# Reordering the opening of an adaLN transformer block: who normalises, which projections come first, and which engine does the late side products

## The chip, the cores and the metric

One Trainium2 chip, all 8 cores. Each core computes one batch element of the block by itself; nothing is exchanged between cores. The metric is the device time of the slowest core in microseconds (us).

## The reference, cut to what matters

Per batch element: x is 512 tokens by 512 features, 8 heads of 64, feed-forward width 1408.

```python
mod = silu(c) @ wmod                       # 512 -> 6*512: sa, ca, ga, sb, cb, gb
ga, gb = sign(.) * max(|.|, 0.25)
h = layernorm(x) * (1 + ca) + sa
q, k, v = h @ Wq + bq, h @ Wk + bk, h @ Wv + bv
w = softmax(q @ k.T / sqrt(64))            # per head
x = x + ga * ((w @ v) @ Wo + bo)
h = layernorm(x) * (1 + cb) + sb
x = x + gb * ffn(h)                        # silu(gate) * up, then down; int32 weights with scales
```

Everything is wanted at float32 accuracy, so each large product is done in three parts with a high and a low half of each operand (high x high, high x low, low x high), in the matmul format fp32r.

## The kernel before, in words

Every engine runs a list of instructions written by hand; semaphores tie them. There is no scheduler: an engine's order is the order of the calls in its block. The stages that matter here:

**Loads (SyncE).** One hardware queue, in this order: `small`, the four token tiles of x, the modulation weights SA and CA in two halves each, Wq, Wk, Wv in two halves each, bv, then GA, SB, CB, GB (1 MB each), and between them the copies that spread q and k of the pairs of heads 1 to 3 over partitions (`spread_q`, `spread_k`).

**First layer norm.** VectorE takes the moments, GpSimd the power -0.5, VectorE one Newton step (`inv_std`), and GpSimd writes the normalised tiles xn (L1614). TensorE turns them (`turn_norm`, L658, 16 transposes of 128x128) into the banks SC[2], SC[3], TB[0], TB[1].

**Modulation.** silu(c) @ wmod is done per kind as a sum over four row blocks (`first_mod_product` for SA and CA and `mod_product` for CB and GB on VectorE; `mod_scaled` on ScalarE plus `mod_added` on GpSimd for GA and SB), then four one-column matmuls against ones (`mod_columns`, L523). ScalarE adds the 1 to CA (L974) and computes h32 = xn * (1+ca) + sa from the banks (L979). VectorE rounds h32 to hT_hi (L1296); hT_lo = h32 - hT_hi is done half on GpSimd (L1624), half on VectorE (L1301). The three parts of the projections are W_hi x hT_hi, W_lo x hT_hi, W_hi x hT_lo.

**Projections and first heads.** Projections are taken in pairs of heads: 12 matmuls of 512 columns for a pair's q or k (`first_projection`, `project`, L513), and 12 for each token tile of v (`values`, L589). TensorE's order is q0, k0, v0, q1, scores of head 0, v1, k1, q2, v2, v3, scores of head 1, then the loop over the heads. `keep_warm` issues transposes of the identity that nobody reads (L631: 60, 6, 17, 4 and 9 of them).

**Heads.** Per head and key block j: ScalarE takes exp (L923), GpSimd divides the rows by their sum (`divide`, L1548), TensorE turns (`turn`, L563), ScalarE writes the high half (L929), VectorE the low half (L1224), TensorE multiplies with v (L572, L573). Between them TensorE fills in k2, q3 and k3 (`fill`). GpSimd also multiplies Wo by the gate (`scale_wo`, L1568), and later takes the feed-forward tiles.

## Time and profile before

| | us |
|---|---|
| median of 3 runs (lowest to highest) | 204.13 (204.01 to 204.62) |
| the profiled execution, own time | 204.29 |
| its span on the slowest core (core 2) | 202.5 |
| spans of the eight cores | 198.8 to 202.5 |
| PE busy | 184.6 (91%) |
| DVE / ACT / POOL busy | 137.9 / 120.8 / 85.4 |

PE is TensorE's matmuls, DVE VectorE, ACT ScalarE, POOL GpSimd, SP SyncE. All times of the trace are us from the start of core 2's span unless another core is named. "PEclk" is the clock granted to TensorE as a share of 2.4 GHz, so 0.50 is 1.2 GHz. The own time of the execution is 1.8 us above the span, and 0.16 us above the median.

### The profile page before, as it was taken

The page shows a single profiled execution, that of the slowest core. Times are in us where ns is not written, and L with a number is a line of the kernel's source. Part 1 is how long each engine was busy: PE and PEld are TensorE (multiplying, and loading weights), DVE is VectorE, ACT ScalarE, POOL GpSimd, SP SyncE. Part 2 cuts the span into 40 slices and gives each one's busy share as a digit, 9 for nine tenths or more (in the row PEclk, how much of TensorE's full clock was granted, in tenths as well). Part 3 has the DMA queues.
Part 4 walks back from the last instruction along what each step waited for, and adds up shares of the span by engine and source line. Part 5 has one row for each costly group of instructions (what it writes and reads, how often), then busy time and mean ns, then how long its engine had stood idle before and what let it go on. Part 6 is the DMA issues. An engine that isn't in the chain of part 4 may idle for free.

```text
span 202.5 us, 2784 instructions; the slowest of 8 cores (198.8 to 202.5 us)
## 1 busy us (share of the span) xinstructions
PE 184.6 (91%) x994; PEld 153.4 (76%) x994; DVE 137.9 (68%) x246; ACT 120.8 (60%) x226; POOL 85.4 (42%) x84
## 2 busy tenths in 40 slices
PE   6939879999999999898999998999999999999950
PEld 6939768888888788576666776689998788889920
DVE  1688598687789968499797757978634544345560
ACT  3000758875266968999999696756578565414210
POOL 5159520659034697677698891312000000000150
PEclk9985969999999999999999999999999999999995
DMA  5999999231286479769997000000000000000022
GB/s 102 272 343 307 346 320 300 89 72 36 65 194 254 100 185 265 217 142 283 330 318 297 0 3 2 2 0 0 3 0 2 0 3 0 0 0 3 0 108 108
DMA packets 10898, 25.68 MB, mean 127 GB/s; under 512 B 1280, under 2 KB 1280, under 8 KB 10880
## 3 DMA queue, kind: packets, MB, share of 16 engines
q1 hardware_dynamic: 10880, 25.45, 42.3%
q8 instruction: 10, 0.16, 0.4%
q14 instruction: 8, 0.07, 0.1%
HBM read 20.47 MB, written 1.05 MB: 106 GB/s over the span
## 4 chain that ended last, share of the span: by engine, by line
PE 52%; DVE 17%; ACT 16%; issue 5%; DMA 4%; POOL 3%; SPq 1%; POOLq 1%; DVEq 0%; ACTq 0%
PE banks L513 11%; PE banks L814 10%; PE banks L589 5%; PE banks L563 5%; DMA wmod_stage<-wmod 4%; ACT square_out L961 3%; PE banks L549 3%; PE banks L835 2%; PE banks L550 2%; ACT pr L923 2%; PE banks L841 2%; ACT w_ff L968 2%; PE banks L572 2%; DVE g L1472 2%; PE banks L523 2%
## 5 line engine op out<-in xcount | busy, mean ns | idle before, releaser
L1548 POOL TENSOR_TENSOR pr<-pr,rinv 128x512 f32<-128x512 f32 x30 | 32.1, 1093 | 19.6 <-DVE rinv L1220 19.3
L814 PE MATMUL banks<-h_lo,w_ff 128*128 128x256 f32 (+1 forms) x136 | 26.2, 315 | 0.4 <-DVE h_lo L1422 0.4
L814 PE MATMUL banks<-h_hi,w_ff 128*128 128x256 f32 (+1 forms) x136 | 26.2, 315 | 0.1
L1658 POOL TENSOR_TENSOR xr<-xr,t 128x512 f32<-128x512 f32 x3 | 3.8, 1285 | 51.5 <-DVE t L1459 51.5
L923 ACT ACTIVATE pr<-banks,negmax 128x512 f32<-128x512 f32 x32 | 22.0, 696 | 3.3 <-DVE negmax L1215 3.2
L1224 DVE TENSOR_TENSOR pt_lo<-banks,pt_hi 128x512 fp32r<-128x512 f32 x32 | 20.9, 682 | 4.3 <-ACT pt_hi L929 4.3
L814 PEld LDWEIGHTS banks<-h_hi,w_ff 128*128 128x128 f32 x136 | 21.1, 190 | 2.8 <-issue 0.5
L814 PEld LDWEIGHTS banks<-h_lo,w_ff 128*128 128x128 f32 x136 | 20.7, 190 | 2.2 <-DVE h_lo L1422 0.6
L929 ACT ACTIVATE pt_hi<-banks 128x512 fp32r<-128x512 f32 x32 | 18.7, 606 | 5.1 <-PE banks L563 5.1
L1469 DVE SCALAR_TENSOR_TENSOR a_sb<-tanh_sb,banks 128x256 f32<-128x256 f32 (+1 forms) x17 | 8.5, 499 | 18.0 <-ACT tanh_sb L1090 17.6
L563 PEld LDWEIGHTS banks<-ident,pr 128*128 128x128 f32 x128 | 14.3, 140 | 7.0 <-DVE pt_lo L1224 5.1
L1106 ACT ACTIVATE g_hi<-g 128x256 fp32r<-128x256 f32 (+1 forms) x17 | 8.2, 480 | 19.1 <-DVE g L1472 19.1
L1215 DVE TENSOR_REDUCE negmax<-banks 128x2 f32<-128x1024 f32 x16 | 19.2, 1209 | 0.1
L563 PE MATMUL banks<-ident,pr 128*128 128x128 f32 x128 | 17.9, 277 | 1.1 <-DVE pt_lo L1224 0.8
L961 ACT ACTIVATE square_out<-w_raw 128x1536 bf16<-128x1536 int32 x11 | 16.3, 1479 | 0.2
L631 PE MATMUL banks<-ident 128*128 128x128 f32 x96 | 14.3, 316 | 1.7 <-POOL ident L1532 1.7
L631 PEld LDWEIGHTS banks<-ident 128*128 128x128 f32 x96 | 13.6, 168 | 1.8 <-POOL ident L1532 1.7
L549 PE MATMUL banks<-kt,qt 128*128 128x512 f32 x32 | 13.6, 426 | 1.3 <-ACT pr L923 1.2
L1090 ACT ACTIVATE tanh_sb<-banks,sg_half 128x256 f32<-128x256 f32 (+1 forms) x17 | 9.0, 529 | 8.8 <-PE banks L814 8.8
L1480 DVE TENSOR_TENSOR g_lo<-g,g_hi 128x256 fp32r<-128x256 f32 (+1 forms) x17 | 8.5, 502 | 8.3 <-ACT g_hi L1106 8.3
L835 PE MATMUL banks<-w_ff,g_hi 128*128 128x512 f32 x44 | 13.4, 401 | 0.3 <-ACT g_hi L1106 0.2
L572 PE MATMUL banks<-pt_hi,v_sb 128*128 128x512 f32 x32 | 13.5, 422 | 0.0
(153 smaller groups left out, 405.6 us busy)
## 6 DMA issues: line engine op xcount, KB each, us to landing
w_raw<-w_ffn SPq DMA_DIRECT2D x11, 768.0 KB, 10.6
wmod_stage<-wmod SPq DMA_DIRECT2D x4, 1024.0 KB, 14.6
wmod_stage<-wmod SPq DMA_DIRECT2D x4, 512.0 KB, 8.7
kt<-k_hi SPq DMA_DIRECT2D x12, 128.0 KB, 2.3
xr<-x SPq DMA_DIRECT2D x4, 256.0 KB, 4.8
wq_stage<-w_q SPq DMA_DIRECT2D x2, 512.0 KB, 11.6
wk_stage<-w_k SPq DMA_DIRECT2D x2, 512.0 KB, 13.4
wv_stage<-w_v SPq DMA_DIRECT2D x2, 512.0 KB, 13.9
```

The lines of the kernel that those rows point to most:

```text
L513: mm = pe.matmul(bank, lhs, rhs, start=(i == 0), stop=(i == 3 * KT - 1))
L549: pe.matmul(SC[st], qt[:, pb, w, rows], kt[:, pb, w, :], start=True, stop=False)
L563: mm = pe.transpose(TB[n % 2][:, st * P:(st + 1) * P], pr[:, h % 2, st, j * P:(j + 1) * P], ident[:, :])
L572: pe.matmul(pv_bank(h), lhs, pt_hi[:, j, :], start=(j == 0), stop=False)
L631: pe.transpose(PVB[:, 0:P], ident[:, :], ident[:, :])
L814: mm = pe.matmul(bank, lhs, (h2_lo if part == 1 else h2_hi)[:, k, t0:t1], start=(n == 0), stop=(n == KT * parts - 1))
L923: act.activation(pr[:, h % 2, st, :], SC[st], ACT.Exp, bias=negmax[:, h % 2, st:st + 1], scale=1.0, accum_out=ssum[:, h % 2, st:st + 1]).t ...
L929: act.activation(pt_hi[:, j, :], TB[n % 2], ACT.Copy).then_inc(pt_hi_done, 1)
L961: act.activation(square_out[:, :, :], w_raw[m][:, :, :], ACT.Square, accum_out=squares[:, m:m + 1])\
L1215: dve.tensor_reduce(negmax[:, h % 2, st:st + 2], psum[:, st:st + 2, :], AXX, ALU.max, negate=True)\
L1224: dve.tensor_tensor(pt_lo[:, j, :], TB[turn_pos(h, j) % 2], pt_hi[:, j, :].bitcast(F32), ALU.subtract).then_inc(pt_lo_done, 1)
L1548: pool.tensor_tensor(row_, row_, rinv[:, h % 2, st:st + 1].to_broadcast([P, S]), ALU.mult)\
```

## The change

- xn: tile 0 on VectorE right after the Newton step, tiles 1 to 3 on ScalarE; none on GpSimd.
- CA is loaded in three pieces. VectorE sums only row blocks 0 to 2; block 3 goes to TensorE as a matmul against silu(c) in the same bank (`scale_columns`).
- hT_hi is written by ScalarE straight from the banks. h32 is computed again from the banks by VectorE (blocks 0 to 2) and ScalarE (block 3), and all of hT_lo is on VectorE.
- Wq_hi: first half on VectorE, second half on GpSimd in two pieces.
- TensorE: 72 filler transposes at the start and none later. q of pairs 0, 1 and 2 together (`first_queries`), with W_lo last, then k0, k1, v0, v1, scores of head 0, v2, v3, scores of head 1. The banks PVB, SC[1] and SC[0] hold q1, q2 and k0.
- Head 0 is divided on VectorE (`divide_first`).
- GB's products move from VectorE to ScalarE (scaled, inside head 0) and GpSimd (added, in head 1); SB's additions on GpSimd move behind the divisions of head 1. CB stays on VectorE, in two parts, the second inside the start of head 0.
- SyncE issues `spread_q(1)` ahead of CB and GB.

```diff
-WARM_START, WARM_TURNS, WARM_NORM, WARM_FEATURES = 60, 6, 17, (0, 4, 9, 0)
+WARM_START, WARM_TURNS, WARM_SCALES, WARM_NORM = 72, 0, 0, 0
+MADE = [(0, 0), (1, 0), (2, 0), (0, 1), (1, 1), (2, 1), (3, 0), (3, 1)]
+TAKEN = [(0, 0), (1, 0), (0, 1), (2, 0), (1, 1), (2, 1), (3, 0), (3, 1)]
...
+        PJ_BANKS = {(1, 0): PVB, (2, 0): SC[1], (0, 1): SC[0]}
...
             load_wmod(GA)
             load_wmod(SB)
+            spread_q(1)
             sp.wait_ge(norm_turned, KT)
             load_wmod(CB)
-            sp.wait_ge(h_lo_first, KT // 2)
-            sp.wait_ge(h_lo_last, KT // 2)
+            sp.wait_ge(h_lo_done, KT)
             load_wmod(GB)
-            spread_q(1)
             spread_k(1)
...
+            def first_queries():
+                for k in range(KT):
+                    pe.wait_ge(h_hi_done, k + 1)
+                    if k == 0:
+                        pe.wait_ge(w_hi_done[0], 1)
+                    if k >= KT // 2:
+                        pe.wait_ge(wq_hi_last, k - KT // 2 + 1)
+                    for pair in range(3):
+                        pe.matmul(pj_bank(pair, 0), W_hi[0][:, k, pair * P:(pair + 1) * P], hT_hi[:, k, :],
+                                  start=(k == 0), stop=False)
...
+            def scale_columns():
+                pe.wait_ge(ca_loaded[2], 16)
+                pe.wait_ge(silu_step, 3)
+                for f in range(KT):
+                    pe.matmul(PJ[:, f:f + 1], wmod_st[CA][:, KT - 1, f * P:(f + 1) * P],
+                              c_silu[:, KT - 1:KT], start=(f == 0), stop=False)
+                pe.wait_ge(mod_prod[CA], 1)
...
-            turn_norm(0)
+            for t in range(ST):
+                turn_norm(t)
...
             mod_columns([SA], SC[0], 0)
-            turn_norm(1)
-            turn_norm(2)
-            turn_norm(3)
-            keep_warm(WARM_TURNS)
-            mod_columns([CA], SC[1], 0)
-            keep_warm(WARM_NORM)
-            first_projection(0, 0)
-            first_projection(0, 1)
+            scale_columns()
+            first_queries()
+            first_keys(0)
+            first_keys(1)
             values(0)
-            first_projection(1, 0)
+            values(1)
             scores(0, range(ST))
-            values(1)
-            first_projection(1, 1)
-            first_projection(2, 0)
             values(2)
             values(3)
             scores(1, range(ST))
...
             act.wait_ge(const_ready, 1)
+            act.wait_ge(rstd_done, 1)
+            for t in range(1, ST):
+                act.activation(xn[:, t, :], xr[:, t, :], ACT.Identity, bias=shift[:, t:t + 1],
+                               scale=rstd[:, t:t + 1]).then_inc(ln_done, 1)
...
                 act.wait_ge(norm_turned, f + 1)
-                act.activation(h32[:, f, :], NORM_BANKS[f], ACT.Identity, bias=modc[:, SA, f:f + 1],
-                               scale=modc[:, CA, f:f + 1]).then_inc(h32_done, 1)
+                act.activation(hT_hi[:, f, :], NORM_BANKS[f], ACT.Identity, bias=modc[:, SA, f:f + 1],
+                               scale=modc[:, CA, f:f + 1]).then_inc(h_hi_done, 1)
...
+                if h == 0:
+                    mod_scaled(GB)
...
+            def divide_first(st0):
+                dve.wait_ge(rinv_done, st0 // 2 + 1)
+                for st in range(st0, st0 + 2):
+                    row_ = pr[:, 0, st, :]
+                    dve.tensor_scalar(row_, row_, rinv[:, 0, st:st + 1], None, ALU.mult).then_inc(p_first_done, 1)
...
-            pool.wait_ge(rstd_done, 1)
-            for t in range(ST):
-                pool.tensor_scalar(xn[:, t, :], xr[:, t, :], rstd[:, t:t + 1], shift[:, t:t + 1], ALU.mult, ALU.add)\
-                    .then_inc(ln_done, 1)
...
             mod_added(GA)
-            mod_added(SB)
-            for st in range(ST):
-                divide(0, st)
             for h in range(H):
                 if h < H - 1:
                     for st in range(ST if h + 1 < H - 1 else ST // 2):
                         divide(h + 1, st)
...
+                if h == 0:
+                    mod_added(SB)
+                if h == 1:
+                    mod_added(GB)
```

What the tables move is seen in the order of instructions. TensorE from the last column sums on; before (banks are PSUM, h and W the operands above):

```order
L523 MATMUL banks<-ones,wmod_stage_108 128x1 x3
L631 MATMUL banks<-ident 128x128 x17
L513 MATMUL banks<-hT_hi,Wq_hi 128x512 [waits w_q_hi_done,h_hi_done]
L631 MATMUL banks<-ident 128x128 x4
L513 MATMUL banks<-hT_hi,Wq_hi 128x512 [waits h_hi_done]
L631 MATMUL banks<-ident 128x128 x9
L513 MATMUL banks<-hT_hi,Wq_hi 128x512 [waits w_q_hi_done,h_hi_done]
L513 MATMUL banks<-hT_hi,Wq_hi 128x512 [waits h_hi_done]
L513 MATMUL banks<-hT_hi,Wq_lo 128x512 [waits w_q_lo_done]
```

and after:

```order
L706 MATMUL banks<-ones,wmod_stage_108 128x1 [waits mod1_prod]
L706 MATMUL banks<-ones,wmod_stage_108 128x1 x3
L657 MATMUL banks<-hT_hi,Wq_hi 128x512 [waits w_q_hi_done,h_hi_done]
L657 MATMUL banks<-hT_hi,Wq_hi 128x512 x2
L657 MATMUL banks<-hT_hi,Wq_hi 128x512 [waits h_hi_done]
L657 MATMUL banks<-hT_hi,Wq_hi 128x512 x2
L657 MATMUL banks<-hT_hi,Wq_hi 128x512 [waits wq_hi_last,h_hi_done]
L657 MATMUL banks<-hT_hi,Wq_hi 128x512 x2
```

Each block of features now feeds three matmuls instead of one, and no filler stands between them. GpSimd, from the additions for GA to the divisions of head 3; before (L1560 and L1562 are `mod_added`, L1548 `divide`, kinds 109, 110 and 112 are GA, SB and GB):

```order
L1560 TENSOR_TENSOR wmod_stage_109<-wmod_stage_109 128x1024 [waits mod2_part]
L1562 TENSOR_TENSOR wmod_stage_109<-wmod_stage_109 128x512 [waits mod2_part]
L1560 TENSOR_TENSOR wmod_stage_110<-wmod_stage_110 128x1024 [waits mod3_part]
L1562 TENSOR_TENSOR wmod_stage_110<-wmod_stage_110 128x512 [waits mod3_part]
L1548 TENSOR_TENSOR pr<-pr,rinv 128x512 [waits rinv_done]
L1548 TENSOR_TENSOR pr<-pr,rinv 128x512
```

and after, from the divisions of head 1:

```order
L1631 TENSOR_TENSOR pr<-pr,rinv 128x512 [waits rinv_done]
L1631 TENSOR_TENSOR pr<-pr,rinv 128x512
L1643 TENSOR_TENSOR wmod_stage_110<-wmod_stage_110 128x1024 [waits mod3_part]
L1645 TENSOR_TENSOR wmod_stage_110<-wmod_stage_110 128x512 [waits mod3_part]
L1631 TENSOR_TENSOR pr<-pr,rinv 128x512 [waits rinv_done]
L1631 TENSOR_TENSOR pr<-pr,rinv 128x512
L1631 TENSOR_TENSOR pr<-pr,rinv 128x512 [waits rinv_done]
L1631 TENSOR_TENSOR pr<-pr,rinv 128x512
L1643 TENSOR_TENSOR wmod_stage_112<-wmod_stage_112 128x1024 [waits mod5_part]
L1645 TENSOR_TENSOR wmod_stage_112<-wmod_stage_112 128x512 [waits mod5_part]
L1713 TENSOR_TENSOR bo_bc<-bo_bc,gate_a 128x512 [waits bo_loaded,gate_done]
```

The additions for SB now stand between the divisions of heads 1 and 2, those for GB between head 2's and the work on bo, Wo and head 3.

## Rows read from the trace of the kernel before

**Rows 1.** Stage: length, busy PE PEld DVE ACT POOL, PEclk, DMA share, GB/s.

```profile
56.38:82.00 25.62, 25.62 (x142) 21.46 (x141) 22.07 (x39) 19.56 (x44) 17.49 (x17) 1.00 0.75 202
```

**Rows 2.** Timeline of TensorE, dense stage: start, us, engine, line, out<-in, count.

```profile
30.96 1.09 PE L513 MATMUL banks<-hT_hi,Wk_hi 128*128 128x512 f32 x4
...
56.38 1.03 PE L563 MATMUL banks<-ident,pr 128*128 128x128 f32 x8
```

**Rows 3.** Timeline of the opening, columns as in rows 2, [idle before].

```profile
9.39 1.03 POOL L1542 TENSOR_TENSOR rstd<-veps,neg_half 128x4 f32<-128x4 f32 x1 [5.74 <-DVE veps L1125]
11.07 0.75 DVE L1151 SCALAR_TENSOR_TENSOR wmod_stage<-wmod_stage,c_silu 128x512 f32<-128x512 f32 x1
12.59 4.99 POOL L1614 TENSOR_SCALAR xn<-xr,rstd,shift 128x512 f32<-128x512 f32 x4 [2.17 <-DVE shift L1138]
14.78 3.34 DVE L1151 SCALAR_TENSOR_TENSOR wmod_stage<-wmod_stage,c_silu 128x512 f32<-128x512 f32 x3
20.18 0.95 PE L523 MATMUL banks<-ones,wmod_stage 128*128 128x1 f32 x8
21.23 0.26 ACT L974 ACTIVATE modc<-banks,ones 128x4 f32<-128x4 f32 x1 [18.30 <-PE banks L523]
21.53 2.79 ACT L979 ACTIVATE h<-banks,modc 128x512 f32<-128x512 f32 x4
22.86 1.27 POOL L1624 TENSOR_TENSOR hT_lo<-h,hT_hi 128x512 fp32r<-128x512 f32 x1 [1.67 <-DVE hT_hi L1296]
23.01 1.40 DVE L1296 CAST hT_hi<-h 128x512 fp32r<-128x512 f32 x1 [0.24 <-ACT h L979]
27.02 1.22 PE L513 MATMUL banks<-hT_hi,Wq_hi 128*128 128x512 f32 x2 [1.06 <-DVE hT_hi L1296]
```

**Rows 4.** Stretches of 1 us of the opening, columns as in rows 1.

```profile
13.00:14.00 1.00, 0.14 (x1) 0.15 (x2) 0.96 (x2) 0.00 (x0) 1.00 (x2) 0.66 1.02 285
20.00:21.00 1.00, 1.00 (x11) 1.00 (x10) 0.28 (x1) 0.00 (x0) 1.00 (x1) 0.93 0.99 371
27.00:28.00 1.00, 0.98 (x2) 0.88 (x3) 1.00 (x3) 1.00 (x2) 0.00 (x0) 0.50 1.06 354
30.00:31.00 1.00, 1.00 (x5) 0.78 (x5) 1.00 (x2) 0.00 (x0) 0.00 (x0) 0.81 0.90 270
```

**Rows 5.** Groups by line and form, first 60 us: busy, mean ns | idle before.

```profile
L1190 DVE SCALAR_TENSOR_TENSOR Wk_lo<-wk_stage,Wk_hi 128x1024 fp32r<-128x1024 f32 x2 | 2.3, 1209 | 0.0
L1301 DVE TENSOR_TENSOR hT_lo<-h,hT_hi 128x512 fp32r<-128x512 f32 x2 | 1.3, 678 | 0.0
L1147 DVE TENSOR_SCALAR wmod_stage<-wmod_stage,c_silu 128x512 f32<-128x512 f32 x2 | 1.0, 484 | 1.3 <-DMA wmod_stage<-wmod 1.3
L951 ACT ACTIVATE wmod_stage<-wmod_stage,c_silu 128x512 f32<-128x512 f32 x8 | 5.1, 712 | 0.0
```

**Rows 6.** Core 5's GpSimd, timeline: the wait for Wq.

```profile
19.98 1.05 POOL L1620 TENSOR_SCALAR Wq_hi<-wq_stage 128x1024 fp32r<-128x1024 f32 x1 [2.34 <-DMA wq_stage<-w_q]
```

**Rows 7.** Timeline of GpSimd, from GA's additions to head 3's divisions.

```profile
35.22 2.40 POOL L1560 TENSOR_TENSOR wmod_stage<-wmod_stage 128x1024 f32<-128x1024 f32 x1 [8.54 <-ACT wmod_stage L951]
37.69 1.30 POOL L1562 TENSOR_TENSOR wmod_stage<-wmod_stage 128x512 f32<-128x512 f32 x1
58.97 2.04 POOL L1548 TENSOR_TENSOR pr<-pr,rinv 128x512 f32<-128x512 f32 x2 [8.02 <-DVE rinv L1220]
67.57 4.04 POOL L1548 TENSOR_TENSOR pr<-pr,rinv 128x512 f32<-128x512 f32 x4 [3.55 <-DVE rinv L1220]
72.81 2.54 POOL L1568 TENSOR_TENSOR wo_stage<-wo_stage,gate_a 128x512 f32<-128x512 f32 x2
```

**Rows 8.** Timeline of ScalarE and TensorE, in heads 0 and 3.

```profile
62.93 1.09 ACT L929 ACTIVATE pt_hi<-banks 128x512 fp32r<-128x512 f32 x2 [1.92 <-PE banks L563]
...
81.72 1.03 PE L563 MATMUL banks<-ident,pr 128*128 128x128 f32 x8
...
84.54 0.61 ACT L929 ACTIVATE pt_hi<-banks 128x512 fp32r<-128x512 f32 x1
```

More of the change, by code:

```diff
@@ L273, in adaln_block @@
         scales_ready = sem("scales_ready")
-        mod_half_loaded = [[sem(f"mod{n}_half{i}_loaded") for i in range(2)] for n in (SA, CA)]
+        sa_loaded = [sem(f"sa_half{i}_loaded") for i in range(2)]
+        ca_loaded = [sem(f"ca_part{i}_loaded") for i in range(3)]
         mod_part = [sem(f"mod{n}_part") for n in range(KINDS)]
@@ L504, in step_of_projection @@
                 part, k = divmod(i, KT)
-                return ((0, 2, 1)[part] if pair == 0 and qk == 1 else part), k
+                return ((0, 2, 1)[part] if pair < 2 and qk == 1 else part), k
             def project(bank, pair, qk, steps=range(3 * KT)):
@@ L705, in _ @@
                 if h == 0:
-                    pe.wait_ge(pj_done, 4)
+                    pe.wait_ge(pj_done, taken(1, 0))
                     mod_columns([GA], PVB, 0)
@@ L1139, in inv_std, with first_mod_product @@
                     .then_inc(rstd_done, 1)
-            def first_mod_product(kind, i):
+            def first_mod_product(kind, ks, last):
                 w = wmod_st[kind]
-                dve.wait_ge(mod_half_loaded[kind][i], 16)
-                for k in range(i * KT // 2, (i + 1) * KT // 2):
+                for k in ks:
                     if k == 0:
@@ L1175, in _ @@
             add_eps(slice(0, ST))
+            inv_std(slice(0, ST), 0)
+            dve.wait_ge(newton_step, 3)
+            dve.tensor_scalar(xn[:, 0, :], xr[:, 0, :], mv[:, 0, 0:1], rstd[:, 0:1], ALU.subtract, ALU.mult)\
+                .then_inc(ln_first, 1)
             dve.wait_ge(silu_step, 3)
-            first_mod_product(SA, 0)
-            inv_std(slice(0, ST), 0)
-            first_mod_product(SA, 1)
-            first_mod_product(CA, 0)
-            first_mod_product(CA, 1)
+            for i in range(2):
+                dve.wait_ge(sa_loaded[i], 16)
+                first_mod_product(SA, range(2 * i, 2 * i + 2), KT - 1)
+            dve.wait_ge(ca_loaded[0], 16)
+            first_mod_product(CA, range(0, 2), KT - 2)
+            dve.wait_ge(ca_loaded[1], 16)
+            first_mod_product(CA, range(2, 3), KT - 2)
             def split_lo(w, i):
-                dve.wait_ge(w_hi_done[w], i + 1)
+                if w == 0 and i == 1:
+                    dve.wait_ge(wq_hi_last, 2)
+                else:
+                    dve.wait_ge(w_hi_done[w], i + 1)
                 if w == 3 and i == 0:
@@ L1324, in _ @@
             row_maxima(1, 2)
+            mod_product(CB, range(2, KT))
             for h in range(H):
```

195 lines of the change are left out of this document (112 added, 83 removed).

## The prediction

> **What bounds the kernel now.** I read the stages first, then TensorE's own timeline, then the opening in order of time. From 56.38, where head 0's first turn starts, to 82 TensorE is busy all the time while VectorE, ScalarE and GpSimd have 3.5, 6 and 8 us to spare [rows 1]. The stage ahead of it is the same: from the first matmul of k0 to that turn TensorE runs 112 matmuls of 512 columns (8 projections or value tiles of 12, and 16 for scores) in 56.38 - 30.96 = 25.42 us, 0.227 each, with no gap [rows 2]. So whatever lets the dense run start earlier moves everything behind it, as long as TensorE stays the last to be ready. Call T the start of head 0's first turn; before, T = 56.38.
>
> In the opening each step waits for the one before [rows 3]: the power ends at 10.42; VectorE is then still in the first half of SA's sum, to 11.82; xn starts on GpSimd at 12.59 and takes 4.99; CA's sum ends at 18.12; its column matmuls only run at 20.18 to 21.13, behind transposes and fillers; ScalarE adds the 1 and starts h32 at 21.53; VectorE rounds, and the third feature block's matmul is released at 27.02. TensorE's clock fell to 1.2 GHz during 13 to 14, after it had idled for want of xn, was back at 2.4 during 20 to 21, fell again at 27 after the idle microsecond ahead of it, and was back during 30 to 31 [rows 4].
>
> **The change, step by step (core 2).**
>
> Newton at once: from SA's first half to xn was 12.59 - 11.82 = 0.77, now counted from about 10.5, so rstd and shift stand at 11.3. VectorE's xn 0 is a tensor_scalar of 0.48 [rows 5] and ends at 11.8; ScalarE's three, at 0.7 each (as h32 [rows 3]), by 13.5. The 72 fillers end by about then, so turns cost nothing.
>
> The sums: SA is 0.48 + 3 x 0.75 = 2.7, to 14.5; CA's three blocks 0.48 + 2 x 0.75 = 2.0, to 16.5, against 18.12. The 0.75 is the step with GpSimd idle; the last three of CA took 3.34, 1.11 each, while GpSimd wrote xn [rows 3]. By the Trainium skill, "SBUF — State Buffer", section "Who interferes with whom", a VectorE instruction with two SBUF inputs and a GpSimd instruction that reads SBUF exclude each other for a whole instruction. The rounding at 23.01 agrees (1.40, ending after GpSimd's 1.27); the 1.11 of these sums does not, as whole exclusion next to instructions of 1.25 would double 0.75; the sum goes by the rows, and by the rule it would be 0.7 more where GpSimd's Wq half meets VectorE's hT_lo.
>
> Columns: 0.95 for four column matmuls, then 0.3 to the first feature block: 16.5 + 0.05 + 0.95 + 0.3 = 17.8, against 21.53. ScalarE now writes hT_hi itself, 0.70 a block: 18.5, 19.2, 19.9, 20.6. VectorE needs its half of Wq_hi first, about 0.95 from 16.6: hidden.
>
> Q of three pairs: 36 matmuls, 8.2 us, from 18.5 end at 26.7 if nothing stops them. VectorE's side: h32 is there at 20.5, hT_lo 4 x 0.65 to 23.1, Wq_lo 2 x 1.21 to 25.5 [rows 5], then six matmuls, 1.4: 26.9. The two agree, 26.9. Then the order of instructions has 124 - 36 = 88 matmuls before head 0's turn (both kernels have 124): 20.0. T = 46.9 at full clock. Covers, all thin: k1 needs q0's bank empty, VectorE gets there at 25.5 + 2.4 + 1.5 = 29.4 and TensorE at 29.6; if that cover goes, VectorE's lateness is paid 1:1. Head 0's scores end at about 40, exps (0.7 each) and VectorE's four divisions (0.48) and the first CB part (1.2) fit in the 5.4 of v2 and v3 plus 1.8 of scores. The second q spreading waits for SyncE, which no longer stands behind CB and GB; it lands about a microsecond before it is wanted.
>
> The clock is the term I can't read. TensorE has nothing but column matmuls from about 14 to 18.5, a longer thin stretch than the one ahead of 27, and no filler. I take one fall to 1.2 GHz inside Q, lasting as the one at 27 did, 3.4 us: 1.7 us of matmul lost, of which 0.25 was slack: +1.4. Ends: 0 (no fall), and 3.4 (a stretch of 6.9 as the first, all on Q). I take the one from the row at 27, since as there dense matmuls follow at once. **T = 48.3**, 8.1 earlier.
>
> Behind T two things are new. (a) VectorE does CB's last two steps, 1.5, at the start of head 0, ahead of head 1's reciprocals; head 1's first division on GpSimd started at T + 2.6 [rows 7], now at T + 3.8, and head 1's last ends at about T + 8.8 where its turn wanted it at T + 8.2: **+0.6**. ScalarE's four scalings for GB, 4 x 0.65 (0.71 with overlap [rows 5]), fit in its idle 1.9 at 61.0 to 62.9 [rows 8] but for 0.7, which VectorE's lateness covers. (b) GpSimd gets SB's and GB's additions, 2.40 + 1.30 each [rows 7], among the divisions. SB's falls in its idle 3.55 ahead of head 2: T + 8.8 + 3.7 = 12.5, divisions to T + 16.6, wanted at T + 17.2. GB's isn't hidden: to T + 20.3, bo to 21.6, Wo to 24.1, head 3's four divisions to T + 28.2; before, head 3's turn was at 81.72 = T + 25.3. That is 2.9 late; but its output was taken up by ScalarE only at 84.54, some 1.9 after it was there [rows 8]: **+0.9** on the path. Bounds: 0 if ScalarE's queue hides all of it, 2.9 if none. GA's additions, the changed banks and SyncE's order cost nothing as TensorE covers them; GB's load and sum stand ahead of the second feed-forward tile on SyncE, which is wanted tens of us later.
>
> Sum against the profiled execution's own 204.29: -8.1 + 0.6 + 0.9 = -6.6, so **197.7**; the median of the runs, 204.13, is 0.16 below that execution, which I leave inside the rounding.
>
> **The rivals.**
>
> *Little clock loss.* If the clock stays at 2.4 through Q and ScalarE hides GpSimd's lateness, -9.5 + 0.6: 195.4. For: TensorE no longer idles from 10.8 to 13.9. Against: it idles later.
>
> *The dense run is held up.* Either 6.9 us at 1.2 GHz on Q (+2.0: 199.7), or Wq late: on core 5 its first half came at 19.98 [rows 6]. Then the first matmul is at about 20.9, 2.4 after my 18.5, and the slowest core gives 200.1, if that core has no slack elsewhere. The slowest core of eight counts, and each core has its own clock and its own landings, which speaks for something of it. The Trainium skill, "TensorE: Matmul & The Clock Gate", section "What's actually happening", has the half rate as the state that only activity ends: by it, dropping the 36 later fillers leaves Q's first matmuls at half rate. What that would make is this rival, 199.7.
>
> *Slower than before: GpSimd becomes the bound of heads 1 to 3.* From T + 3.8 it has 4.1 (head 1), 3.7, 4.04, 3.7, 1.3, 2.5, 4.1: 23.4, to T + 27.2 at least. That is near the 25.3 at which head 3 is wanted. Should its instructions stretch by 1.4 next to VectorE's, as VectorE's sums stretched from 0.75 to 1.11 next to GpSimd's [rows 3], it is T + 36.6, 11.3 late, 9.4 after ScalarE's slack: 204.3 - 8.1 + 0.6 + 9.4 = 206.2. It decides from a stretch of about 1.35 on. Against: GpSimd's divisions took 1.02 and 1.01 each next to a busy VectorE [rows 7].
>
> *No real move of T.* If one of the thin covers is gone for most of the gain (VectorE, with all of hT_lo, Wq_lo and Wk_lo), T comes back towards 52: about 201.5.
>
> **How the numbers follow.** Forecast 0.50, with its own range of 196.4 to 199.0; little clock loss 0.20; held up 0.20; T regained only in part 0.05; slower 0.05. Leaving out the last two and the edges: 194.8 to 200.8. A measurement of this kernel can tell about 0.3%, 0.6 us, from no change. Faster by more: 0.94; within: 0.02; slower: 0.04. The slower rival gives the 0.04 and half of the 0.02; the other half is a T regained only in part together with some of that lateness.
>
> **What would show it.** First matmul of q at about 18.5 and head 0's first turn at 48 to 49 on the slowest core; CA's sum ending near 16.5 with steps of 0.75; TensorE at 1.2 GHz for 3 to 4 us somewhere in 17 to 25; no gap of TensorE above 0.5 between 28 and T; GpSimd without idle from head 1's divisions to head 3's, and TensorE waiting for GpSimd's pr ahead of head 3's first turn. The step on the clock is wrong if there is no stretch at 0.50 after 17, or one above 5 us. The whole is wrong if TensorE waits for VectorE between q and v0, or if the distance from T to the end grows by more than 3 us over the 146.1 of before.

## The result and the profile after

The changed kernel takes 201.04 us in the median of 4 runs (200.60 to 202.13), the kernel before 204.07 beside it: 0.9855 of it, with an interval of 0.9811 to 0.9899. It is faster, by 3.0 us; forecast were 6.6, and 201.04 lies just outside the range. The execution with the profile took 200.96, its slowest core (core 0) 199.2. In 22 of the 23 executions of the three kernels below that add fillers behind the first 72, and in some of the others, one to three pairs of neighbouring cores (0 and 1, 2 and 3, 4 and 5, 6 and 7) ran at a mean clock of 0.80 to 0.86; the times and ratios given leave those executions out.

The cores of that execution (span, mean granted clock):

```profile
core 0: 199.2 us, clock 0.968
core 1: 196.0 us, clock 0.981
core 2: 194.6 us, clock 0.987
core 3: 197.6 us, clock 0.976
...
core 7: 198.7 us, clock 0.969
```

Core 2's opening, the timeline to set beside [rows 3]:

```profile
10.97 0.54 DVE L1236 TENSOR_SCALAR xn<-xr,mv,rstd 128x512 f32<-128x512 f32 x1
11.16 2.23 ACT L1022 ACTIVATE xn<-xr,shift,rstd 128x512 f32<-128x512 f32 x3 [8.20 <-DVE shift L1195]
14.78 1.61 DVE L1207 SCALAR_TENSOR_TENSOR wmod_stage<-wmod_stage,c_silu 128x512 f32<-128x512 f32 x2
16.45 1.05 PE L706 MATMUL banks<-ones,wmod_stage 128*128 128x1 f32 x8
17.54 0.27 ACT L1025 ACTIVATE modc<-banks,ones 128x4 f32<-128x4 f32 x1 [4.15 <-PE banks L706]
17.84 2.79 ACT L1030 ACTIVATE hT_hi<-banks,modc 128x512 fp32r<-128x512 f32 x4
18.67 4.60 PE L657 MATMUL banks<-hT_hi,Wq_hi 128*128 128x512 f32 x12 [1.17 <-ACT hT_hi L1030]
...
48.51 1.03 PE L578 MATMUL banks<-ident,pr 128*128 128x128 f32 x8
```

The same on core 0, the slowest:

```profile
14.36 1.05 PE L535 MATMUL banks<-ones,wmod_stage 128*128 128x1 f32 x8 [0.31 <-DVE wmod_stage L1207]
15.71 1.87 PE L702 MATMUL banks<-c_silu,wmod_stage 128*128 128x1 f32 x8 [0.29 <-DMA wmod_stage<-wmod]
17.43 1.84 PE L706 MATMUL banks<-ones,wmod_stage 128*128 128x1 f32 x8
19.61 2.79 ACT L1030 ACTIVATE hT_hi<-banks,modc 128x512 fp32r<-128x512 f32 x4
20.45 3.78 PE L657 MATMUL banks<-hT_hi,Wq_hi 128*128 128x512 f32 x8 [1.17 <-ACT hT_hi L1030]
```

and core 0's stretches of 1 us (length, busy PE PEld DVE ACT POOL, PEclk, DMA share, GB/s):

```profile
15.00:16.00 1.00, 0.70 (x6) 0.62 (x5) 0.90 (x2) 0.00 (x0) 0.00 (x0) 0.78 0.95 266
16.00:17.00 1.00, 1.00 (x6) 1.00 (x6) 0.41 (x2) 0.00 (x0) 0.00 (x0) 0.50 1.06 365
...
25.00:26.00 1.00, 1.00 (x4) 0.77 (x3) 1.00 (x2) 0.91 (x1) 0.00 (x0) 0.60 1.03 315
26.00:27.00 1.00, 1.00 (x6) 0.83 (x5) 1.00 (x2) 0.00 (x0) 0.00 (x0) 1.00 0.97 303
```

On core 2 everything up to q is where the forecast had it, within 0.3 us; head 0's first turn, T, is at 48.51 against 48.3. Its clock was at 1.2 GHz (0.50) for 3.4 us from 18.8. On core 0 the clock fell at 15.6, ahead of the eight column matmuls of L702: these took 1.87 us where core 2 took 1.03, L706 1.84 against 1.05, so that hT_hi came at 19.61 and q at 20.45 (of these 1.8 us against core 2 some 0.2 are the wait for CA's last piece, 0.29 ahead of L702); the clock came back at 25.8, and T was 51.18. In half-microsecond stretches of all cores, the low stretch, in which the granted clock reads 0.50, is 3.4 us long on cores 2, 4 and 6 (T = 48.45 to 48.54), 6.8 on 1, 3 and 5 (49.75 to 50.18) and 10.2 on 0 and 7 (51.18, 51.29).

Behind T, on core 2, TensorE's timeline with what it waited for, then VectorE's and GpSimd's in the same place:

```profile
57.27 1.06 PE L578 MATMUL banks<-ident,pr 128*128 128x128 f32 x8 [0.23 <-POOL pr L1631]
61.90 1.13 PE L542 MATMUL banks<-gate_diag,ones 128*128 128x512 f32 x2 [1.26 <-DVE k_lo L1271]
...
77.65 1.06 PE L578 MATMUL banks<-ident,pr 128*128 128x128 f32 x8 [1.47 <-POOL pr L1631]
```

```profile
58.45 2.73 DVE L1361 TENSOR_SCALAR gate_diag<-ident,gate_col 128x128 f32<-128x128 f32 x4
61.10 0.74 DVE L1271 SCALAR_TENSOR_TENSOR k_lo<-banks,small,k_hi 128x512 fp32r<-128x512 f32 x1
```

```profile
57.09 2.38 POOL L1643 TENSOR_TENSOR wmod_stage<-wmod_stage 128x1024 f32<-128x1024 f32 x1
59.55 1.35 POOL L1645 TENSOR_TENSOR wmod_stage<-wmod_stage 128x512 f32<-128x512 f32 x1
```

In the kernel before, the same four gate_diag instructions had no GpSimd beside them and took 0.86 us:

```profile
65.89 0.86 DVE L1287 TENSOR_SCALAR gate_diag<-ident,gate_col 128x128 f32<-128x128 f32 x4
```

How far each kernel is behind T, from TensorE's timelines, in us. "Head 2" is where the first transposes of its first two key blocks start, and the second half of a head is where those of its other two start. The first two columns are the same on every core within 0.05, but for the last row of the second (139.72 to 139.90). For the kernels of the experiments one core is given, without a low clock behind T but for the third column:

| start of | before | changed | SB + GB late | CB late | SB early | bias late | three edits |
|---|---|---|---|---|---|---|---|
| head 1 | 8.17 | 8.76 | 8.76 | 8.33 | 10.88 | 8.76 | 8.42 |
| head 1, second half | 12.18 | 14.35 | 12.84 | 13.51 | 14.95 | 14.34 | 12.61 |
| head 3 | 25.34 | 29.14 | 27.27 | 29.18 | 29.31 | 27.89 | 26.47 |
| head 3, second half | 30.06 | 32.36 | 30.70 | 32.39 | 32.81 | 32.19 | 30.48 |
| last down matmul | 137.7 | 139.9 | 147.9 | 139.5 | 140.4 | 139.8 | 137.6 |

The changed kernel is 2.2 us further behind T than the one before. Of these 0.6 are there at head 1's start, and all of 2.2 at its second half, where TensorE had waited 1.26 us for k_lo. At head 3 it is 3.8 behind, and at the second half of head 3 again 2.3. (The expectations below call the row at 12.18 head 2, and the one for the three edits also counts head 0's second half, at 5.9, as head 1.)

**From forecast to result.** On the slowest core, against the forecast's own terms: first matmul of q at 20.45 for 18.5, +1.95; from q to T 30.73 for 29.8, +0.9; from T to the last down matmul 139.9 for 137.7 + 1.5, +0.7; from there to the end 8.1 where core 2 had 8.5 before, -0.3. Together +3.3 (3.25 before rounding), and 197.7 + 3.3 = 201.0.

### The profile page after: what moved, and what is told of

It is laid out like the page before. It is cut to its first block, busy times and chain, and to the rows that moved or that the text cites. A ratio compares the mean times of both kernels' runs of the same rounds, so it can differ in the third digit from the quotient of the medians.

```text
span 199.2 us, 2754 instructions; the slowest of 8 cores (194.6 to 199.2 us)
## 1 busy us (share of the span) xinstructions
PE 182.5 (92%) x978; PEld 150.6 (76%) x978; DVE 136.2 (68%) x248; ACT 126.2 (63%) x234; POOL 73.6 (37%) x76
## 3 DMA queue, kind: packets, MB, share of 16 engines
HBM read 20.47 MB, written 1.05 MB: 108 GB/s over the span
## 4 chain that ended last, share of the span: by engine, by line
PE 58%; DVE 15%; ACT 11%; DMA 5%; issue 4%; SPq 2%; POOL 2%; POOLq 1%; ACTq 0%; DVEq 0%
PE banks L860 20%; PE banks L604 5%; DMA wmod_stage<-wmod 5%; PE banks L525 5%; PE banks L881 4%; PE banks L887 4%; PE banks L578 4%; DVE negmax L1282 3%; PE banks L657 3%; ACT pr L969 2%; DVE pt_lo L1291 2%; ACT square_out L1008 2%; ACT pt_hi L975 2%; PE banks L587 2%; PE banks L588 1%
## 5 line engine op out<-in xcount | busy, mean ns | idle before, releaser
L1631 POOL TENSOR_TENSOR pr<-pr,rinv 128x512 f32<-128x512 f32 x26 | 27.4, 1076 | 15.1 <-DVE rinv L1287 14.8
L969 ACT ACTIVATE pr<-banks,negmax 128x512 f32<-128x512 f32 x32 | 22.1, 699 | 2.1 <-DVE negmax L1282 1.9
L1643 POOL TENSOR_TENSOR wmod_stage<-wmod_stage 128x1024 f32<-128x1024 f32 x3 | 7.2, 2395 | 20.4 <-ACT wmod_stage L997 20.4
L887 PE MATMUL banks<-w_ff,g_lo 128*128 128x512 f32 x44 | 13.0, 391 | 0.0
## 6 DMA issues: line engine op xcount, KB each, us to landing
wv_stage<-w_v SPq DMA_DIRECT2D x2, 512.0 KB, 13.7
```

Of the source, the lines that this page charges most:

```text
L887: mm = pe.matmul(Y[s], ring(g_lo, i)[:, cols_], w_ff[m][:, 2, :], start=False, stop=last)
L969: act.activation(pr[:, h % 2, st, :], SC[st], ACT.Exp, bias=negmax[:, h % 2, st:st + 1], scale=1.0, accum_out=ssum[:, h % 2, st:st + 1]).t ...
L1631: pool.tensor_tensor(row_, row_, rinv[:, h % 2, st:st + 1].to_broadcast([P, S]), ALU.mult)\
```

## The experiments

**Behind T: who excludes whom.** The first suspicion was the pair of gate_diag and SB's additions.

```diff
-                if h == 0:
+                if h == 1:
                     mod_added(SB)
-                if h == 1:
+                if h == 2:
                     mod_added(GB)
```

> GpSimd adds the ones of SB after head 2's divisions and those of GB after head 3's, one head later each; VectorE's program is unchanged. Theory A (in head 1 VectorE's gate_diag copies and GpSimd's SB additions exclude each other): the four gate_diag operations of core 2, 2.73 us in the changed kernel, take 0.9 us again, TensorE's wait of 1.26 us for k_lo goes, the stretch from head 0's first turn to the last down matmul is 138.3 to 138.7 us on core 2 in place of 139.9, and the kernel takes about 199.6 us. Rival B (head 1 is late because TensorE's own order there waits for VectorE's queue, whatever GpSimd does): gate_diag falls, k_lo stays late by over 0.8 us, and the time stays at 201.0. Rival C (the later additions meet another VectorE copy one head on): the wait moves to head 2 or 3, 201.0 again.

Measured: 211.95 us, 1.0332 of the kernel before (1.0278 to 1.0385). Head 1 went as theory A has it: with GpSimd idle beside it gate_diag takes 0.87, and head 1's second half starts at 12.84, 1.5 earlier:

```profile
59.91 0.87 DVE L1361 TENSOR_SCALAR gate_diag<-ident,gate_col 128x128 f32<-128x128 f32 x4
```

But the last down matmul is 8 us further behind T on core 2, and up to 12 on the others, by something none of the theories had. SyncE's second feed-forward tile lands on GB's stage in memory and waits for GB's additions, and q's spreading of the last pair stands behind it in SyncE's queue (timeline of SyncE, core 2):

```profile
65.18 17.23 SPq L426 DMA_DIRECT2D w_raw<-w_ffn  x2
82.50 0.47 SPq L435 DMA_DIRECT2D qt<-q_hi  x1
```

SyncE stood 17.23 us on those two where it had 4.54 in the changed kernel. TensorE then waited 3.83 us at the start of head 4, and its clock fell:

```profile
88.40 1.94 PE L578 MATMUL banks<-ident,pr 128*128 128x128 f32 x8 [3.83 <-POOL pr L1631]
```

At 95.4 it waited 3.42 us more, for something that the profile does not name. The low clock behind 86 lasts 6.8 to 17.1 us on the eight cores. So the test confirms the price of the exclusion and shows that GB's additions must not move one head later.

With SB alone moved, and to the other side, ahead of head 1's divisions:

```diff
             mod_added(GA)
+            mod_added(SB)
             for h in range(H):
...
-                if h == 0:
-                    mod_added(SB)
```

> GpSimd adds SB ahead of head 1's divisions (it waits 9.7 us there) in place of behind them; no other edit, and GB and the transfers behind it stay where they are. Theory A (gate_diag and the additions exclude each other, and TensorE waits for k_lo behind them): gate_diag 0.9 us, head 2's first turn 12.8 to 13.0 us behind head 0's in place of 14.35, and since no transfer is delayed as it was when GB moved too, the last down matmul is 138.2 to 138.6 us behind head 0's first turn in place of 139.9; 199.6 us. Rival B (SB's additions end at 53.1 us, so head 1's divisions start 1.0 us late and head 1's first turn waits): head 1's turn 0.6 to 1.0 us later and half of the gain gone, 200.3 us. Rival C (the gain is eaten further on by another limit, for example by ScalarE): 201.0 us.

Measured: 202.44 us, 0.9914 of the kernel before (0.9877 to 0.9951) where the changed kernel had 0.9855 (0.9811 to 0.9899), so nothing gained, nearer to a loss. The collision moved with the additions. They now meet CB's two late steps on VectorE, which took 3.65 us for 1.53 (VectorE, then GpSimd, core 2):

```profile
51.82 3.65 DVE L1220 SCALAR_TENSOR_TENSOR wmod_stage<-wmod_stage,c_silu 128x512 f32<-128x512 f32 x2
```

```profile
50.83 2.39 POOL L1643 TENSOR_TENSOR wmod_stage<-wmod_stage 128x1024 f32<-128x1024 f32 x1 [7.03 <-ACT wmod_stage L997]
53.30 1.63 POOL L1645 TENSOR_TENSOR wmod_stage<-wmod_stage 128x512 f32<-128x512 f32 x1
```

pt_lo stands behind them in VectorE's queue, and TensorE waited 1.62 us for it in head 0's second half:

```profile
58.54 0.66 PE L578 MATMUL banks<-ident,pr 128*128 128x128 f32 x4 [1.62 <-DVE pt_lo L1291]
```

GpSimd's divisions were late too, as rival B said, but it is VectorE that TensorE waits for. On cores 1, 5 and 7, among them the slowest, the clock fell at 59 for 3.4 us, and the last down matmul is 141.5 behind T where the others have 140.4.

**CB's late steps.** Moved alone from ahead of head 0 to the end of head 1:

```diff
             row_maxima(1, 2)
-            mod_product(CB, range(2, KT))
...
                 if h in FILL:
                     proj_lo(*FILL[h])
+                if h == 1:
+                    mod_product(CB, range(2, KT))
```

> The two last steps of CB's product (1.53 us each on VectorE, just ahead of head 0's work) go to the end of head 1 in VectorE's program. Theory A (they stand on the path from the last V tile to head 0's first turn and from there to head 1's): 0.6 us less, from head 0's first turn being earlier or from the turns behind it, 200.4 us. Rival B (they stand in time that VectorE had over): no change, 201.0 us. Rival C (at the end of head 1 they add 3.06 us to a queue that is late by then, k_lo's and gate_diag's lateness included): head 2's turn 1 to 2 us later, 202 to 203 us.

Measured: 200.15 us, 0.9785 (0.9741 to 0.9829), an interval that overlaps the changed kernel's, and the last down matmul 139.5 behind T on every core, for 139.7 to 139.9. Head 1's second half starts 0.84 earlier, but half is lost again: the two steps now stand beside GpSimd's second GB addition and its products for bias and Wo, and take 3.42 us (VectorE, core 3):

```profile
68.49 3.42 DVE L1220 SCALAR_TENSOR_TENSOR wmod_stage<-wmod_stage,c_silu 128x512 f32<-128x512 f32 x2
```

GpSimd's two products took 1.74 and 2.98 there, for 1.30 and 2.52 in the changed kernel. That is theory A with a smaller size behind T (0.2 to 0.4 for 0.6), and the exclusion a third time. The expectation has 1.53 us for each of the steps; it is the time of both, so rival C would have added 1.53, not 3.06.

Both together, with one step at the end of head 1 and one in VectorE's wait of head 2:

```diff
+                if h == 2:
+                    mod_product(CB, range(3, KT))
                 if h in FILL:
                     proj_lo(*FILL[h])
+                if h == 1:
+                    mod_product(CB, range(2, 3))
```

> The one before, and CB's two last steps moved from the start of head 0 to the end of head 1 and to the wait of head 2 in VectorE's program. Theory A (both effects add: 1.3 us of gate_diag, 0.5 us of CB's steps, which lost 0.5 of 0.9 us again when both stood at the end of head 1 and took 1.7 us each beside GpSimd's additions): the last down matmul 137.5 to 137.9 us behind head 0's first turn, 198.9 us. Rival B (they are the same time counted twice, since both end at the one wait of TensorE for k_lo): 199.6 us as the one before. Rival C (the step ahead of k_lo in head 2 makes that late): 200.2 us.

Measured: 202.0 us, 0.9876 (0.9807 to 0.9944), no better than the changed kernel. Head 1's second half starts at 13.67, 0.7 earlier, but head 3 only at 28.9: TensorE waits there for GpSimd, 1.97 us in place of 1.47, and behind this wait the clock falls on four cores (0, 2, 6 and 7); on core 2 (stretches, columns as before):

```profile
78.00:80.00 2.00, 0.82 (x5) 0.85 (x6) 0.89 (x2) 2.00 (x6) 2.00 (x2) 0.87 0.10 6
80.00:82.00 2.00, 2.00 (x8) 1.71 (x8) 1.04 (x3) 1.75 (x5) 2.00 (x3) 0.50 0.55 166
```

On core 4, whose clock stayed up, the last down matmul is 138.5 behind T; on core 2 it is 140.1. The clock isn't all of it: on cores 3 and 5 it stayed up too, but TensorE waited 1.44 and 2.07 us in head 4 for something that the profile does not name, and with 139.8 and 140.4 core 5 was the slowest of the eight.

**Is GpSimd's lateness at head 3 on the path?** The product of output bias and gate, ahead of head 3's divisions, goes behind them:

```diff
                 if h == 1:
                     pool.wait_ge(gate_done, 1)
+                if h == 2:
                     pool.wait_ge(bo_loaded, 16)
                     pool.tensor_tensor(bo_bc[:, :], bo_bc[:, :], gate_a[:, :], ALU.mult).then_inc(bo_scaled, 1)
```

> Only GpSimd's product of the output bias and the gate (1.30 us) moves, from ahead of head 3's divisions to behind them. Theory A (at head 3 GpSimd's lateness is time that ScalarE's exponentials would have cost anyway): head 3's first turn comes 27.8 us behind head 0's in place of 29.1, TensorE's wait of 1.47 us for GpSimd falls to about 0.2, waits of 0.4 us each for ScalarE's exponentials come back behind it as they stood before the change, and the last down matmul stays at 139.6 to 139.9 us behind head 0's first turn: 201.0 us. Rival B (my prediction's term: GpSimd's lateness at head 3 is on the path): the whole 1.3 us arrives at the end, 199.7 us.

Measured: 201.08 us, 0.9828 (0.9795 to 0.9862); the last down matmul is at 139.8, as before this edit. Theory A, to the number. TensorE's wait for GpSimd falls to 0.27, and ScalarE's waits come back (TensorE, core 1):

```profile
77.50 1.06 PE L578 MATMUL banks<-ident,pr 128*128 128x128 f32 x8 [0.27 <-POOL pr L1631]
...
81.23 0.50 PE L562 MATMUL banks<-kt,qt 128*128 128x512 f32 x1 [0.43 <-ACT pr L969]
```

These stood in the kernel before too (core 2):

```profile
84.05 0.50 PE L549 MATMUL banks<-kt,qt 128*128 128x512 f32 x1 [0.38 <-ACT pr L923]
```

**The three edits.** The bias product as just shown, CB's steps one by one, and SB's additions cut in two: the first ahead of head 1's divisions, when CB's steps have left, the second behind them.

```diff
             mod_added(GA)
+            mod_added(SB, (0,))
...
                 if h == 0:
-                    mod_added(SB)
+                    mod_added(SB, (1,))
```

> Three edits: the bias product as in the kernel before this; SB's first addition (2.40 us) ahead of head 1's divisions and only its second (1.30 us) behind them; CB's last two steps at the end of head 1 and in VectorE's wait of head 2. Theory A (GpSimd has 9.7 us of idle time that ends at 52 us, the first addition fits in front without delaying the divisions, the second ends before gate_diag starts, and with the bias product out of the way head 3 is no longer held by GpSimd): gate_diag 0.9 us, head 1's turns at 5.9 and 8.2 us, head 2's at 12.3, head 3's at 26 to 27 us behind head 0's, no low clock at 80 us, last down matmul 138.0 to 138.4 behind head 0's first turn against 139.9: 199.3 us with the same slowest clock. Rival B (head 1's divisions are delayed as they were when all of SB stood ahead, since SB's own scalings on ScalarE end only at 49.3 us and the additions stretch beside VectorE): head 1's second turn waits 0.8 us or more, and 0.7 us less is gained: 200.0 us. Rival C (VectorE's steps of CB next to GpSimd take 1.7 us each and hold head 2): 200.5 us.

Two of seven executions had no pair of cores at the low mean clock, with 198.64 and 199.15 us; so the same kernel ran again:

> The kernel with three edits behind head 0 (bias product late, SB's first addition early, CB's last steps late) once more, unchanged: last down matmul 137.6 us behind head 0's first turn, low stretches of 3.4 to 10.2 us in the opening, 198.6 to 199.2 us, 0.97 to 0.98 of the kernel before. If the two comparable executions so far were lucky ones, 200 us.

Measured: 199.08 us (198.07 to 200.22), 0.9756 (0.9722 to 0.9790), below the changed kernel's interval. The last down matmul is 137.6 behind T, as before the change (137.7): the whole loss behind T is gone (137.5 to 137.8 on 15 of the 16 cores of the two profiled executions, 138.5 on one). How much of it each of the three edits gives back is not shown, as no run leaves one of them out with SB's additions cut in two. GpSimd, then VectorE, on core 5 of the first of the two:

```profile
49.04 2.38 POOL L1647 TENSOR_TENSOR wmod_stage<-wmod_stage 128x1024 f32<-128x1024 f32 x1 [7.02 <-ACT wmod_stage L997]
51.38 2.04 POOL L1634 TENSOR_TENSOR pr<-pr,rinv 128x512 f32<-128x512 f32 x2
...
56.38 1.28 POOL L1651 TENSOR_TENSOR wmod_stage<-wmod_stage 128x512 f32<-128x512 f32 x1
```

```profile
58.09 0.86 DVE L1361 TENSOR_SCALAR gate_diag<-ident,gate_col 128x128 f32<-128x128 f32 x4
```

The divisions follow at T + 3.2, where they stood at T + 3.6 in the changed kernel, and the 1.28 ends 0.4 us ahead of gate_diag.

**One part undone: head 0's divisions on GpSimd again.**

```diff
-            divide_first(0)
...
+            for st in range(ST):
+                if st % 2 == 0:
+                    pool.wait_ge(rinv_done, st // 2 + 1)
+                row_ = pr[:, 0, st, :]
+                pool.tensor_tensor(row_, row_, rinv[:, 0, st:st + 1].to_broadcast([P, S]), ALU.mult)\
+                    .then_inc(p_first_done, 1)
```

> One part undone: head 0's four divisions go back from VectorE to GpSimd (1.02 us each there, 0.44 on VectorE). Theory A (they were in time that VectorE had over, and GpSimd is idle then): head 0's first turn on a core with one low stretch of 3.4 us at 48.5 us as in the changed kernel, 201.0 us. Rival B (GpSimd's divisions end at about 48.1 and each meets VectorE's copies, so that head 0's first turn waits for them): 0.5 to 1.0 us later, 201.8 us. Rival C (VectorE, with 1.8 us less to do ahead of head 0, brings head 1's maxima and CB's steps forward): head 1 and 2 earlier by 0.5 us, 200.5 us.

Measured: 200.74 and 202.02 us. On cores 4 and 5, with a low stretch of 3.4 us, T is 29.98 and 29.74 behind the first matmul of q; in the changed kernel 29.6 to 29.8. Behind T the last down matmul is at 139.6 to 139.8, for 139.7 to 139.9. Within what two executions tell, this part of the change brings nothing: theory A. GpSimd needs 4.65 us for the four and is done at 48.4, just in time, and CB's second step takes 1.41 beside it:

```profile
43.79 4.65 POOL L1702 TENSOR_TENSOR pr<-pr,rinv 128x512 f32<-128x512 f32 x4 [1.48 <-DVE rinv L1287]
```

**The clock in the opening.** Fillers in the three gaps (between the turns, between the column sums, and ahead of q), by one line:

```diff
-WARM_START, WARM_TURNS, WARM_SCALES, WARM_NORM = 72, 0, 0, 0
+WARM_START, WARM_TURNS, WARM_SCALES, WARM_NORM = 72, 2, 4, 12
```

> TensorE gets 2, 4 and 12 transposes of 128 columns in the three places of the opening that have none (before the turns of the conditioning vector, between its products, between the two column matmuls and the normalised tiles). Theory A (the low clock follows from TensorE's idle stretches between 14 and 18 us): the cores whose granted clock stays at half for 6.8 or 10.2 us come down to 3.4 us, the slowest core's span falls from 199.2 to 196.5 us, the kernel takes about 198.3 us. Rival B (the fall comes whatever stands in those gaps, or narrow transposes don't count): the low stretches keep their lengths, 201.0 us. Rival C (the fillers themselves are late and hold the column matmuls back): head 0's first turn 0.3 us later on all cores, 201.3 us.

One of seven executions had no pair of cores at the low mean clock, with 199.24 us. In the profiled one only cores 4 and 5 had it: their granted clock reads 0.81, neither 0.50 nor 1.00, from 26 to 184 us without a break. On cores 0 and 2 the clock never falls in the opening. TensorE on core 2:

```profile
17.66 1.51 PE L646 MATMUL banks<-ident 128*128 128x128 f32 x12
18.97 3.02 PE L657 MATMUL banks<-hT_hi,Wq_hi 128*128 128x512 f32 x12
```

and its stretches:

```profile
17.00:18.00 1.00, 1.00 (x11) 1.00 (x11) 0.30 (x1) 0.16 (x1) 0.00 (x0) 1.00 1.10 279
18.00:19.00 1.00, 1.00 (x12) 0.97 (x10) 0.40 (x1) 0.97 (x3) 0.02 (x1) 1.00 0.82 195
```

From q to T it is 28.7 us there; in the changed kernel it is 29.6 to 29.8 with 3.4 us of low clock and 30.6 to 31.1 with more. Cores 1 and 3 have 3.4 us, and the T of cores 0 to 3 are 47.7 to 49.3. Cores 6 and 7 still fell at about 18, for 6.8 us (T = 51.5 and 51.1). So the fillers shorten the low stretches, which bears out theory A in part, and do not do away with them. The time is another matter. The same line on the kernel with two edits, beside it the changed kernel as yardstick:

> The one before, and 2, 4 and 12 transposes as fillers in the opening. Theory A (they shorten the low clock in the opening, and the long low stretch of a whole die that six of seven executions of the first filler kernel had is the chip's doing on that day): slowest core's clock 0.977 to 0.99, 197.0 us, disturbed executions as rare as those of the kernels beside it. Rival B (the fillers themselves bring on the lower clock of a die): most executions 208 to 212 us again, while the three kernels beside it have at most one or two such executions. Rival C (no effect on the opening's clock): 198.9 us.

> The changed kernel itself once more, unchanged, as the yardstick for the three kernels beside it: 201.0 us, the slowest core's granted clock 0.967, its low stretch of 10.2 us in the opening where it has one; in the execution with the profile the four gate_diag operations take 2.7 us. If instead the low stretches of this chip are 3.4 and 6.8 us on every core, the kernel takes 199 to 200 us, and the clock, not the work behind head 0, is what the 201.0 us was made of.

Measured: all eight executions with fillers had pairs of cores at the low mean clock (209 to 213 us), and of the changed kernel's own six five had them; the sixth took 202.33 us, with low stretches of 3.4, 6.8 and 10.2 us on its cores. It came by pairs of cores, not by whole dies as the expectations have it: in the profiled execution with fillers cores 6 and 7 alone. On the six others of its cores the stretch in the opening is 3.4 us twice, 6.8 twice, and twice there is none. Rival B of the fillers has much for it: the same kernel without them, on the same chip, had such pairs in one execution of six. It isn't shown, as the changed kernel, which has no fillers there either, had them in five of six, and the kernel before, with 17 fillers ahead of q, in 5 of 16 on this chip and 8 of 49 in all. Last, six fillers in one place, just ahead of q, on the kernel with three edits:

```diff
-WARM_START, WARM_TURNS, WARM_SCALES, WARM_NORM = 72, 0, 0, 0
+WARM_START, WARM_TURNS, WARM_SCALES, WARM_NORM = 72, 0, 0, 6
```

> The one before, and six filler transposes in one place of the opening only: between the column matmuls and the first matmul of q. Theory A (TensorE's idle 1.1 us there brings the low stretch that starts at about 18): it is gone or 3.4 us on cores that had 3.4 to 6.8, unchanged on cores that fell at 15.6 to 17; head 0's first turn 0.8 us earlier in the mean of the cores, 198.7 us for the slowest. Rival B (the fillers make no difference): as the one before. Rival C (executions with one die at a clock of about 0.85 come with fillers, whichever place they stand in): most executions at 208 to 212 us, where the three kernels beside it have few.

Measured: again all eight executions had such pairs, where the kernel without the six had them in five of seven on this chip and in none of six on another. In the profiled one four cores fell at 16.4 to 17.4 for 6.8 us all the same, ahead of those fillers; the other four, falling at 18.0 or later, stayed low for 3.4 only, and on none was the stretch gone. That is theory A, for the clock alone.

The other way round, fewer fillers at the start, on the kernel with three edits:

```diff
-WARM_START, WARM_TURNS, WARM_SCALES, WARM_NORM = 72, 0, 0, 0
+WARM_START, WARM_TURNS, WARM_SCALES, WARM_NORM = 0, 0, 0, 0
```

> The same, without any of the 72 filler transposes at TensorE's start. Theory A (the fillers hold the clock through the turns of the normalised tiles and up to about 15 us, and what comes later decides the rest): without them the clock is low from before the turns until dense matmuls have run for a while; the turns take 5.0 us in place of 2.5, the column matmuls 1.85 in place of 1.05, first matmul of q at 20.5 to 21.5 us on every core, low until 24 to 26 us, head 0's first turn at 51.5 to 52.5 on all cores; 200.5 us. Rival B (the fall behind 15 us comes on most cores anyway, so the fillers buy little for the slowest core): 199.5 us at the same slowest core's clock. Rival C (the fillers keep the clock from its later fall): 202.5 us or more.

> The same, with 36 filler transposes in place of 72, so that TensorE stands idle from about 8 us to its first turn at 11.2. Theory A: the clock falls in that idle time, between 8 and 12 us, comes back behind it or stays low for one to three stretches of 3.4 us, and whether it comes back before q decides: head 0's first turn at 49 to 52 us, 199.5 to 200 us. Rival B (a fall that comes early is over before the dense matmuls of q, and the later one doesn't come since the column matmuls follow within it): low stretch over by 19 to 21 us, head 0's first turn at 49 us on all cores, 197.5 us, better than with 72. Rival C (no difference): 198.9 us.

Measured: 201.16 us (0.9857, 0.9822 to 0.9893) with none and 200.18 us (0.9807, 0.9763 to 0.9852) with 36, against 199.08 with 72. The 72 are worth 2.1 us. With 36 the clock falls at 11 to 13 us on all cores, for 13.6 or 13.7 us on four of them (T = 51.7 to 52.1) and for 3.4 on the others, which fall once more at 17.9 to 19.3 (T = 48.9 to 49.8): theory A. Its interval overlaps that of the kernel with 72. With none, q comes at 19.0 to 19.6 on five cores and at 21.7 to 22.1 on three; theory A had expected the late q on all eight.

## Why the prediction was right and where it failed

- **The chain of the opening** held as worked out. xn, SA, CA, columns, hT_hi and q are within 0.3 us of the text on core 2, and so is T. The count of 88 + 36 matmuls is confirmed by the cores that never fell: 28.7 us from q to T against 46.9 - 18.5 = 28.4.
- **The clock: the step that failed.** The text takes one fall, 3.4 us, inside Q, and ends at 6.9. That is right for three cores of eight; on the other five the stretch is above 5 us, which the prediction named as the sign that this step is wrong. The slowest had 10.2 us from 15.6 on, so that not only Q but also the column matmuls ahead of it ran at 1.2 GHz: +1.95 at q, of which about 1.6 are the clock and the rest 0.2 that core 2 has too and 0.2 of waiting for CA's last piece, and +0.9 behind it. That is 2.5 of the 3.3 us. The error was to price one core. Before, core 2 was the slowest because it had low stretches of 6.8 and 3.4 us, 10.2 in all; three others had 10.2 in one. I took 6.8 of these away on the core I looked at; after the change another core has the 10.2. The rival "held up" named this (it speaks of "something of it") and gave 199.7; it stood at 0.20 and came nearer, though its 6.9 us fall short of the 10.2 as well. Its other half, Wq late, did not come: on all eight cores q's first matmul was released by hT_hi. My bound of 6.9 was taken from core 2, although other cores of the same execution show more. The Trainium skill, "TensorE: Matmul & The Clock Gate", section "What's actually happening", has the half rate as the default state that activity ends; the runs with 0, 36 and 72 fillers agree in direction (201.2, 200.2, 199.1 us). With all 72 the clock still falls, at 15.6 to 18.8 on the eight cores of the changed kernel.
- **(a) VectorE's CB steps, +0.6:** right, 0.59 at head 1's start.
- **(b) SB's additions "fall in GpSimd's idle 3.55": wrong**, +1.58 and the second failed step. They fit GpSimd's idle time, but VectorE's gate_diag stands in the same 2.7 us. I had priced exclusion at the 1.11 of CA's steps. The Trainium skill, "SBUF — State Buffer", section "Who interferes with whom", has the second of two instructions wait for all of the first, where the one on VectorE has two inputs in SBUF and GpSimd's reads SBUF, or where VectorE's runs in a fast mode with two ports, which `tensor_scalar` can. The runs agree four times: gate_diag 2.73 for 0.86, CB's steps 3.65 and 3.42 for 1.53, and 0.87 again when GpSimd was idle. I had set that rule aside on one row, [rows 3], where 1.11 stands and whole exclusion would give 1.5; it was priced only for Wq's half and never for gate_diag.
- **GpSimd at head 3, +0.9:** the lateness came (TensorE waits 1.47 us for pr), its cost did not, and the term is 0: in that time TensorE had waited for ScalarE's exponentials, as it does again once the wait for GpSimd is gone. That 0.9 too much here and 1.58 too little at (b) leave only 0.7 between them is luck.
- **The rival on the other side**, GpSimd stretched by 1.35, did not come: its divisions stayed at 1.02. What made a slower kernel in the experiments was a transfer behind its additions.
- **Head 0's divisions on VectorE** were priced as hidden; they are, and so would they be on GpSimd.

**Still open:** why one core falls at 15.6 and another at 18.8 (core 0 waited 0.31 us and then 0.29 more for CA's last piece, but core 5, which waited 0.31 and 0.57, fell only at 18.4); whether the fillers ahead of q bring on the low mean clock of a pair of cores; whether wider matmuls as fillers would hold the clock, which no run shows; and how the 5.2 us by which T came earlier on the slowest core divide over the changes to the opening. These were read from the timelines, and only head 0's division was undone by itself.

## What to carry to other kernels

- Where every core has its own clock, price the slowest one: read the low stretches of all cores before the change, and forecast the worst of them, not the one whose trace lies open.
- Work moved to an idle engine must be checked against what the engine that it can exclude does in just that time, instruction by instruction, and against the transfers that wait for it (8 to 12 us, when GB's additions moved). SB's additions cut in two, each placed beside VectorE instructions that read at most one operand from SBUF, brought gate_diag from 2.73 back to 0.86 us, and with the two other edits the kernel from 201.0 to 199.1; moved whole they met the next of VectorE's instructions and gained nothing.
- A wait may hide another: here GpSimd's replaced ScalarE's at no cost, and taking it away alone brought nothing.
